# The down projection as seven Strassen products a chunk, with the sums of Wdown formed beside the first gate and up

### Which function is being tuned?

```python
x = layernorm(x + attention(x, Wqkv, Wproj))            # not touched
w_gu, w_down = dequant_fp4(...), dequant_fp4(...)       # int4 codes x fp16 scales, groups of 128
gate, up = split(x @ w_gu.T)                            # H = 2048, I = 5632
h = silu(gate) * up
y = h @ w_down.T                                        # [tokens, 5632] x [5632, 2048]
x = layernorm(x + y / sqrt(mean(y * y) + 1e-6))
```

### Which lines change?

The down projection of a chunk becomes one 2x2 Strassen multiplication in Winograd's form: token halves by halves of the contraction index on the left, halves of the contraction index by halves of the output columns on the right. Seven products of 2 column blocks x 4 token tiles x 22 contraction tiles replace eight of that size. `m2`, `m5` and `m1` start their PSUM banks anew; the others add to what stands there, after it was copied or added out. The four sums of Wdown are formed once: in the first gate and up, Wdown is loaded, summed in place on VectorE (22 units of 4 operations) and stored to a second scratch tensor. VectorE also forms four sums of h per chunk and adds `m1`, `m6` and `m7` to y, each from PSUM. Down weights come in pieces of 512 KB with runs of 2 KB, in a ring of six. X has a second buffer for chunk 1, and what is left of finishing chunk 0 follows the operations of the second gate and up, two pieces to an operation in the first eight and one after that.

```diff
+DOWN = ("m2", "m5", "m3", "m1", "m6", "m7", "m4")
+DOWN_FRESH = ("m2", "m5", "m1")
+PIECES = 6
+WD_RING = 6
+T_UNITS = 2 * DN_UT
+T_FIRST = 2
...
+def pe_down(t, S, M, ch, name, c):
...
+            for j in range(2):
+                mm = t.matmul(M.bank(4 * c + tt), left[ut][:, j, tt * 128:(tt + 1) * 128],
+                              w[:, ut % 2, j, :], start=(name in DOWN_FRESH and ut == 0 and j == 0),
+                              stop=(ut == DN_UT - 1 and j == 1), skip_group_check=True)
...
+        for name in DOWN:
+            for c in range(0 if ch == FCH - 1 and name == "m4" else 2):
+                pe_down(t, S, M, ch, name, c)
     pe_down_last(t, S, M)
...
+def dve_t_sums(v, S, M):
+
+    for n in range(T_UNITS):
+        low, high = M.wt[n % T_RING]
+        b11, b21, b12, b22 = (w[:, j:j + 2] for w in (low, high) for j in (0, 2))
+        v.wait_ge(S.t_in[0], 32 * (n + 1))
+        v.tensor_tensor(out=b11, in0=b12, in1=b11, op=ALU.subtract).then_inc(S.t_sum, 1)
+        yield
+        v.tensor_tensor(out=b12, in0=b22, in1=b12, op=ALU.subtract)
+        yield
+        v.wait_ge(S.t_sum, 3 * n + 1)
+        v.tensor_tensor(out=b22, in0=b22, in1=b11, op=ALU.subtract).then_inc(S.t_sum, 1)
+        yield
+        v.wait_ge(S.t_sum, 3 * n + 2)
+        v.tensor_tensor(out=b21, in0=b21, in1=b22, op=ALU.subtract).then_inc(S.t_sum, 1)
+        yield
...
-def dve_gate_up(v, S, M, g):
+def dve_gate_up(v, S, M, g, beside):
...
     v.tensor_tensor(out=tu, in0=a, in1=tu, op=ALU.add).then_inc(S.t_step, 1)
+    next(beside, None)
     v.wait_ge(S.m1_copied, g + 1)
     v.wait_ge(S.t_step, t_steps(g, "sum"))
     v.tensor_tensor(out=v1, in0=v1, in1=tu, op=ALU.subtract).then_inc(S.v_step, 1)
+    next(beside, None)
...
+def dve_h_sums(v, S, M, ch, k):
...
+    out, in0, in1, op = {1: (z1, a21, a22, ALU.add), 2: (z2, z1, a11, ALU.subtract),
+                         3: (a21, a11, a21, ALU.subtract), 4: (a12, a12, z2, ALU.subtract)}[k]
+    for ut in range(DN_UT):
+        tt = v.tensor_tensor(out=out[ut][:], in0=in0[ut][:], in1=in1[ut][:], op=op)
...
+def dve_y_add(v, S, M, ch, name, c):
...
+        v.tensor_tensor(out=y, in0=M.bank(4 * c + tt), in1=y, op=ALU.add).then_inc(S.y_added, 1)
...
+def dve_late_finish(v, S, M, rest):
+
+    yield from rest
+    for c in range(2):
+        dve_y_stats(v, S, M, 0, 2, c)
+        yield
+    yield from dve_finish(v, S, M, 1)
...
-    v.tensor_tensor(out=M.hy[:], in0=y,
...
+    v.scalar_tensor_tensor(out=M.hy[:], in0=y, scalar=1.0,
...
+                           accum_out=M.lastT[tt][:, 2 + oc:3 + oc]).then_inc(S.l_hy, 1)
...
-            dve_gate_up(v, S, M, ch * GU_OPS + op)
-            next(finish, None)
+            dve_gate_up(v, S, M, ch * GU_OPS + op, beside if ch == 0 and op >= T_FIRST else iter(()))
+            for _ in range(0 if ch == 0 and op < T_FIRST else 2 if ch == 0 or op < 8 else 1):
+                next(beside, None)
...
+            if ch == 0 and op < T_UNITS:
+                sp_t_load(y, S, M, op)
+            if ch == 0 and 0 <= op - T_FIRST - 1 < T_UNITS:
+                sp_t_store(y, S, M, op - T_FIRST - 1)
```

More of the change, by code:

```diff
@@ L233, in tiles_stored, with group, tile_end, piece_end @@
 def tiles_stored(r):
-    return 16 * (r // 2 + 1)
-def down_base(hf, oc):
-    return (hf * 4 + oc) * 14
+    return 32 * (r // 2 + 1)
+def group(ch, name, c):
+    return GROUPS * ch + 2 * DOWN.index(name) + c
+def tile_end(ch, name, c, tt):
+    return 9 * group(ch, name, c) + PIECES + tt
+def piece_end(ch, name, c, piece):
+    return 9 * group(ch, name, c) + (piece + 1 if piece < PIECES - 1 else 9)
+def product_end(ch, name):
+    return piece_end(ch, name, 1, PIECES - 1)
+def last_end(tt, c):
+    return 9 * group(FCH - 1, "m4", 0) + 2 * tt + c + 1
+def copied(ch, name, c, tt):
+    return 32 * ch + 8 * ("m2", "m5", "m3", "m4").index(name) + 4 * c + tt + 1
+def added(ch, name, c, tt):
+    return 24 * ch + 8 * ("m1", "m6", "m7").index(name) + 4 * c + tt + 1
+def h_summed(ch, k):
+    return 4 * ch + k
+def piece_of(n):
+    k, piece = divmod(n, PIECES)
+    return DOWN[k // 2], k % 2, piece
+def piece_buffer(ch, n):
+    last = PIECES * (GROUPS - 1)
+    if ch == FCH - 1 and last - PIECES <= n < last:
+        return None
+    return (n + 3 if ch < FCH - 1 and n >= last else n) % WD_RING
+def piece_loads(ch, n):
+    b = piece_buffer(ch, n)
+    return [(k, i) for k in range(ch + 1) for i in range(PIECES * GROUPS)
+            if (k, i) <= (ch, n) and piece_buffer(k, i) == b]
 ONE = """
@@ L358, in __init__, with h_place @@
-        self.res.append(at(t0 + 24576, "res3", [128, H], F32))
+        def h_place(ch, quad, ut):
+            if ch == 0:
+                return r1 + 22528 * quad + 2048 * ut
+            if ut < 3:
+                return r1 + 65536 + 6144 * quad + 2048 * ut
+            if ut < 7:
+                return (r3, r3 + 8192, q1, q1 + 8192)[quad] + 2048 * (ut - 3)
+            return (r3 + 16384, r3 + 24576, q1 + 16384, r1 + 57344)[quad] + 2048 * (ut - 7)
+        self.h = [[[at(h_place(ch, quad, ut), f"h{ch}_{quad}_{ut}", [128, 2, 512], BF16)
+                    for ut in range(DN_UT)] for quad in range(4)] for ch in range(FCH)]
@@ new lines, in __init__ @@
+        z2 = [w0 + 2048 * j for j in range(8)] + [t0 + 14336, t0 + 20480, t0 + 22528]
+        self.z1 = [[at(o + 2048 * ut, f"zone{j}_{ut}", [128, 2, 512], BF16) for ut in range(DN_UT)]
+                   for j, o in enumerate((q1, r1 + 32768))]
+        self.z2 = [at(o, f"ztwo{ut}", [128, 2, 512], BF16) for ut, o in enumerate(z2)]
+        self.wd = [at(o, f"wd{j}", [128, 2, 2, 512], BF16)
+                   for j, o in enumerate((t0 + 16384, r5, r5 + 4096, t0, t0 + 4096, t0 + 8192))]
+        self.wdx = [at(o, f"wdx{j}", [128, 2, 2, 512], BF16)
+                    for j, o in enumerate((w0, w0 + 4096, w0 + 8192, w0 + 12288, r1 + 65536, r1 + 69632))]
@@ new lines, in __init__ @@
+        self.wt = [[at(r1 + 22528 * j + 14336 + 4096 * k, f"wt{j}_{k}", [128, 4, 512], BF16)
+                    for k in range(2)] for j in range(T_RING)]
+        y_at = [[[r3 + 4096 * tt for tt in range(4)], [q1 + 4096 * tt for tt in range(4)],
+                 [q1 + 16384, q1 + 20480, r1 + 57344, r1 + 61440],
+                 [r3 + 16384 + 4096 * tt for tt in range(4)]],
+                [[r1 + 4096 * tt for tt in range(4)], [r1 + 32768 + 4096 * tt for tt in range(4)],
+                 [], [r1 + 16384 + 4096 * tt for tt in range(4)]]]
@@ L359, in __init__ @@
+        self.y = [[[at(o, f"y{ch}_{quad}_{tt}", [128, 1024], F32) for tt, o in enumerate(y_at[ch][quad])]
+                   for quad in range(4)] for ch in range(FCH)]
+        res_at = (t0 + 24576, q1 + 16384, r1 + 49152, *(r3 + 8192 * j for j in range(4)))
+        self.res_bufs = [at(o, f"res{j}", [128, H], F32) for j, o in enumerate(res_at)]
         self.h1b = [at(r5 + 4096 * j, f"h1b{j}", [128, H], F16) for j in range(2)]
@@ L365, in __init__ @@
         self.sgn = at(r4 + 26624, "sgn", [128, 1024], I32)
-        self.lastT = [at(r5 + 14048 + 64 * j, f"lastT{j}", [128, 16], F32) for j in range(4)]
+        self.lastT = [at(r5 + 10624 + 64 * j, f"lastT{j}", [128, 16], F32) for j in range(4)]
         self.hy = at(r5 + 12000, "hy", [128, 512], F32)
@@ L434, in quarter, with x_part, h_tile, down_operand @@
         return w[:, :, 2 * half:2 * half + 2, rows * 128:(rows + 1) * 128]
-    def x_part(self, half, block):
-        return self.X[:, 4 * block:4 * block + 4, 8 * half:8 * half + 8, :]
+    def x_part(self, ch, half, block):
+        return self.X[ch][:, 4 * block:4 * block + 4, 8 * half:8 * half + 8, :]
+    def h_tile(self, g, a):
+        ch, op = divmod(g, GU_OPS)
+        ut, j = divmod(op, 4)
+        return self.h[ch][2 * a + j // 2][ut][:, j % 2, :]
+    def down_operand(self, ch, name):
+        return {"m2": self.h[ch][1], "m5": self.z1[ch], "m3": self.h[ch][1], "m1": self.h[ch][0],
+                "m6": self.z2, "m7": self.h[ch][2], "m4": self.h[ch][3]}[name]
+    def down_weight(self, name, c):
+        src, oc, upper = {"m1": (self.d_wdn, c, 0), "m2": (self.d_wdn, c, 1),
+                          "m3": (self.d_wdn, 2 + c, 1), "m5": (self.d_wdt, c, 0),
+                          "m4": (self.d_wdt, c, 1), "m7": (self.d_wdt, 2 + c, 0),
+                          "m6": (self.d_wdt, 2 + c, 1)}[name]
+        return src[oc, :, :, 2 * upper:2 * upper + 2, :]
+    def res(self, r):
+        if r >= TILES - 4:
+            return self.res_bufs[3 + r - (TILES - 4)]
+        return self.res_bufs[{1: 1, 9: 2, 11: 2}.get(r, 0)]
+    def y_row(self, r):
+        ch, half, tt = r // 8, (r // 4) % 2, r % 4
+        return [self.y[ch][2 * half + k][tt] for k in range(2)]
 def pe_plain(t, S, M):
@@ L677, in pe_gate_up @@
     elif ch >= 1:
[L678 removed]
+        t.wait_ge(S.y_copied, copied(ch - 1, "m4", op, 3))
     elif op == 0:
@@ new lines, in pe_piece @@
+def pe_piece(t, S, M, ch, name, c, piece):
+    n = PIECES * (2 * DOWN.index(name) + c) + piece
```

(217 more changed lines are left out.)

244 lines of the change are left out of this document (98 added, 146 removed).

### What did one profiled run look like?

One profiled execution on the slowest core, in us unless ns is written; L12 is line 12 of the kernel. 1 busy time (PEld: TensorE's weight loads), 2 busy tenths in 40 slices (PEclk: granted clock), 3 DMA queues, 4 the chain that ended last, 5 costly groups with the idle time before them and its releaser, 6 DMA issues.

```text
span 3890.0 us, 83251 instructions; the slowest of 8 cores (3877.6 to 3890.0 us)
## 1 busy us (share of the span) xinstructions
PE 3830.9 (98%) x31745; PEld 2469.3 (63%) x31745; DVE 2295.9 (59%) x4109; ACT 1440.1 (37%) x1739; POOL 216.6 (6%) x409
## 2 busy tenths in 40 slices
PE   7999999999999999999999999999999999999998
PEld 5888888887888888888654444444444444444443
DVE  3467667675776766666157666666122686664036
ACT  0255555555555555666932211111000111111001
POOL 1100000000000000000000000000010000000010
PEclk9999999999999999999999999999999999999999
DMA  8778678687776757777555422222457242223474
GB/s 140 129 123 157 130 144 148 123 155 135 152 144 134 155 121 147 153 140 160 118 151 193 157 87 87 87 87 103 152 179 255 102 152 87 87 98 120 154 251 158
DMA packets 349401, 540.26 MB, mean 139 GB/s; under 512 B 184528, under 2 KB 263376, under 8 KB 327888
## 3 DMA queue, kind: packets, MB, share of 16 engines
q0 software_dynamic: 44352, 183.52, 27.8%
q1 hardware_dynamic: 301056, 329.84, 27.5%
q10 hardware_dynamic: 3600, 21.50, 1.4%
HBM read 572.52 MB, written 115.34 MB: 177 GB/s over the span
## 4 chain that ended last, share of the span: by engine, by line
PE 95%; DMA 2%; DVE 2%; issue 1%; ACT 0%; POOL 0%; DVEq 0%; ACTq 0%; POOLq 0%; SPq 0%
PE pJ L510 14%; PE pS L654 14%; PE pC L603 11%; PE pS L584 11%; PE pJ L520 10%; PE pC L654 8%; PE pS L726 8%; PE pJ L654 6%; PE pJ L626 6%; PE pJ L726 3%; PE pC L726 3%; DMA x<-xc 1%; DMA wraw_scr<-bits 1%; PE pJ L747 0%; PE pC L747 0%
## 5 line engine op out<-in xcount | busy, mean ns | idle before, releaser
L830 ACT ACTIVATE P<-pS 128x1024 bf16<-128x1024 f32 x1024 | 1037.4, 1027 | 494.5 <-PE pS L584 489.9
L603 PE MATMUL pC<-V,P 128*128 128x129 bf16 x8192 | 635.7, 221 | 9.2 <-DVE ctxg L1107 8.8
L584 PE MATMUL pS<-Q,K 128*128 128x512 bf16 x2048 | 611.1, 380 | 1.3 <-ACT P L830 1.0
L603 PEld LDWEIGHTS pC<-V,P 128*128 128x128 bf16 x8192 | 535.8, 98 | 43.3 <-issue 13.2
L510 PE MATMUL pJ<-x,wq 128*128 128x256 bf16 x2256 | 327.4, 273 | 5.4 <-DVE V L1026 2.4
L726 PE MATMUL pS<-wd,hffnT 128*128 128x512 bf16 x1408 | 305.2, 379 | 0.0
L510 PEld LDWEIGHTS pJ<-x,wq 128*128 128x128 bf16 x2256 | 212.7, 98 | 81.0 <-issue 9.7
L1286 DVE BATCH_NORM_STATS2 statY<-y 128x6 f32<-128x512 f32 x60 | 40.6, 691 | 350.8 <-ACT y L897 350.8
L726 PEld LDWEIGHTS pS<-wd,hffnT 128*128 128x128 bf16 x1408 | 137.8, 98 | 166.1
L1554 POOL DMA_DIRECT2D x<-xc x260 | 138.4, 534 | 1661.0 <-PE pJ L520 1601.3
L890 ACT ACTIVATE slo<-tu 128x512 bf16<-128x512 f32 x88 | 55.5, 631 | 471.6 <-DVE tu L1268 471.6
(11 more groups left out here) (185 smaller groups left out, 5368.2 us busy)
## 6 DMA issues: line engine op xcount, KB each, us to landing
x<-xc POOLq DMA_DIRECT2D x264, 512.0 KB, 7.3
wraw<-wraw_scr SPq DMA_DIRECT2D x88, 1024.0 KB, 4.8
wd<-wdn_scr SPq DMA_DIRECT2D x173, 512.0 KB, 3.3
wraw_scr<-bits SPq DMA_DIRECT2D x88, 512.0 KB, 5.6
wdn_scr<-bits SPq DMA_DIRECT2D x44, 512.0 KB, 5.1
T<-xrows SPq DMA_DIRECT2D x16, 1024.0 KB, 8.0
h_scr<-T ACTq DMA_DIRECT2D x16, 1024.0 KB, 6.0
res<-h_scr POOLq DMA_DIRECT2D x16, 1024.0 KB, 8.2
```

The costliest lines, as they stand in the source:

```text
L584: mm = t.matmul(M.pS[n % 2][:, h * 512:(h + 1) * 512], M.K[s % 2][:, l, kt * 128:(kt + 1) * 128], M.Q[s % 2][:, l, qc * 512:(qc + 1) * 512 ...
L603: mm = t.matmul(M.pC[:, o:o + 129], M.P[n % 3][:, h * 512 + qt * 128:h * 512 + (qt + 1) * 128], M.V[s % 2][:, 2 * p + h, l, :], start=(p = ...
L830: a.activation(out=M.P[n % 3][:], in_=M.pS[n % 2][:], func=AF.Exp, bias=0.0, scale=NORM).then_inc(S.exp_done, 1)
```

### What were the times without the change?

| what | us |
|---|---|
| lowest of 3 timed runs | 3890.67 |
| the profiled execution, its own time | 3891.57 |
| its span on the slowest core | 3890.0 |
| TensorE matmul busy | 3830.9 (98%) |
| VectorE busy | 2295.9 (59%) |
| ScalarE busy | 1440.1 (37%) |
| DMA, mean over the span | 139 GB/s |
| DMA, busiest of 40 slices | 255 GB/s |
| mean granted TensorE clock, slowest core | 0.995 |
| gate and up of chunk 0, chunk 1 start at | 2203, 3041 |
| down of chunk 0, chunk 1 start at | 2737, 3573 |
| last matmul ends | 3877 |

### What was expected?

The prediction took TensorE to set the time where the change acts. It summed 3891 - 76 (matmuls) + 12 (late finish) - 1 (end) = 3826 us, 1.7% less, range 3808 to 3852.

### Faster or slower?

Change in run time: -1.1%.

The changed kernel took 3840 to 3865 us, before it 3888 to 3896 us on the same chip: a ratio of 0.9894, 95% interval 0.987 to 0.9918, so 1.1% faster. The profiled execution took 3853.0 us, with a span of 3851.5 us on its slowest core, core 2; before it was core 3 with 3890.0 us. Runs that the chip's second state disturbed are left out of every comparison here.

A forecast was written before the change was run, and what follows sets the result against it.

The forecast's parts named there:

- The matmuls saved: Both down projections: seven products in place of eight, 2464 matmuls for 2816, take 2 x 37.99 = 76.0 us off the path.
- the late finish: Second gate and up: two pieces after each of the first eight operations delay the next sum and stop TensorE, together 12 us.
- seven terms: Second gate and up, TensorE stops from pairs beyond some 2.9 us: about 2.6, 1.6, 2.4, 1.4, 2.4, 0.8 and 1.4 us.
- if nothing new stops TensorE: Both down projections: condition on which 2 x 37.99 = 76.0 us leave the path.
- the traffic of the first gate and up: Transfers of 3 MB per 12.09 us, some 260 GB/s, near the page's busiest 255 GB/s; expected to fit, barely.
- they lie in the idle gaps, and fit: First gate and up: VectorE's 88 sums of Wdown, about 2.7 us an operation beside 8.3 us busy in 12.09, fit.
- The end: Kernel's end: shortens by under 1 us, as product and reduction of hy become one instruction.
- The strongest way to the other side: Added loads and stores delay raw weights some 4 us in 22 operations, smaller pieces starve products: about 3985 us; chance 0.04.

### Why was the prediction right about the matmuls and wrong about what stops them?

Forecast were 3826 us, 1.7% less, with a range of 3808 to 3852; measured were 3840 to 3865 us (eight runs, median 3848), 1.1% less (ratio 0.9894, 0.987 to 0.9918). That is less than 2%, as forecast, but four of the eight times lie above the range. The matmuls saved and the late finish were foreseen; two losses of 13.9 and 10.7 us stood in the sum at nothing.

- **Main cause of the outcome, forecast rightly.** Seven Strassen products in place of eight take 176 of 1408 matmuls, 37.99 us, from each chunk's down projection, where TensorE had no idle time: 2 x 37.99 = 76.0 us. (The forecast's 2464 and 2816 are the matmuls of both chunks.) The first down measured exactly its half, 303.9 to 265.9 us. The sums of h, the adds to y and the copies, all beside products of 38 us, left TensorE idle nowhere in it on the profiled core, and for 1.1 us at most on any core traced.
- **The late finish, forecast at 12 us, measured at 9.9.** The finish is what VectorE still has to do to the first chunk's rows. After each of the first eight operations of the second gate and up it now does two pieces of it, 3.8 to 5.4 us, and the next operation's sum (of the tiles a and tu, which TensorE needs for its product m4) comes late. On a core of a third chip TensorE stopped seven times, for 8.6 us, the longest 1.92; on the profiled core six times, for 7.0 us. Each stop costs 0.16 us more than its idle time, as a matmul's row is drawn 0.379 us long where the next one could start after 0.216, and two pulses at 0.81 of the clock took 1.8 us on the profiled core; with these both come to 9.7 to 9.8 us. With one piece an operation the stage went from 541.5 back to 531.8 us, and the waits were gone. The mechanism held, and the size was off: the forecast's seven terms add up to 12.6, not 12, and they let a pair longer than 2.9 us stop TensorE, where 3.1 us passed the first time and 3.3 us the other six.
- **One step that failed: "if nothing new stops TensorE" in the down projections.** The forecast had 38 us off each; the second gave 27.3, so 10.7 us of loss stood at nothing. The loads of the last product's first weights (the product m4) stood in SyncE's program behind six loads that wait for ring buffers, and so were issued at 3770.5 us, though the memory they go to was free since the product m6 had ended at 3751; and they came into the stretch in which finished rows and the last weights share the DMA engines (share 0.80 to 1.05 from 3760 to 3800 us), so that they landed in a median of 15.3 us. TensorE waited 6.4 and 0.6 us, and its next 22 matmuls took 7.36 us in place of 4.75, as the clock stood at half for 4.9 us. The forecast weighed the traffic of the first gate and up and not this one. With the loads issued as soon as m6 had ended, and nothing else changed, the second down came to 266.1 to 271.0 us; the slowest core's rest is a wait of 3.1 us at the product before, and the low clock behind it.
- **The other step that failed, and the larger loss: "they lie in the idle gaps, and fit".** The forecast put the 88 sums of Wdown on VectorE and their loads and stores at no cost in the first gate and up. For waits this was right: the sums and the 239 to 253 GB/s beside them made TensorE wait nowhere, and on two other chips the stage was 532.7 to 534.6 us with them, as with the sums or most of the transfers left out. But on the first chip the granted clock of die 0 fell to 0.94 (cores 2 and 3) and 0.97 (cores 0 and 1) from 2220 to 2480 us, in pulses of 4 to 6 us at 0.81 of the full 2.4 GHz, while TensorE was never idle and die 1 did the same work at 1.00. That cost the slowest core 13.9 us, the largest of the three losses. It was no single event: in all ten executions of the changed kernel compared on that chip die 0 has a mean clock of 0.983 to 0.994 and die 1 one of 0.995 to 0.998. Die 1 also says what the change gives without it: the median span of its cores went from 3880.9 to 3821.2 us, 59.7 us or 1.5% less, and on the third chip, without the fall, the ratio was 0.9853. Before the change the same stretch ran at 1.00 on die 0 too. So the fall in this stage took both the added work and that chip. Which of the two additions sets it off is open, as the runs that left out one of them met chips that don't fall at all. The trace leans to the traffic: on the slowest core each of the 17 pulses of the stage came behind 4 us in which its DMA engines' share was 0.88 to 1.00, but on core 0 two of 12 came behind 0.50 and 0.76, and pulses are found in attention before the change as well. The Trainium skill, TensorE: Matmul & The Clock Gate, Part 1, tells of a peak-current limiter that takes a whole die to 13/16 of the clock, 0.81, once three of its cores run dense matmuls. The level agrees with the 0.81 here. The rest does not, in these executions: all eight cores ran dense matmuls, at 1.00 in the first down projection; in the stage itself 0.81 and 0.99 lie 4 us apart; and cores 0 and 1 had 12 pulses where cores 2 and 3 of the same die had 17. The measurement decides; what is seen here is a limit that one die of one chip touches now and then.
- **The end.** Forecast was under 1 us less, as product and reduction of hy became one instruction; from the last matmul it is 13.4 us before and 13.8 after, so no gain shows.
- **The strongest way to the other side**, added transfers that delay the raw weights of the gate and up, did not come about: no wait for them is in the trace.

All in all 76.0 us went, 13.9, 9.9 and 10.7 came back, and 3 us lie in the start and the end of the two cores profiled: 38.5 us less. With one piece an operation and the earlier loads together the kernel took 3817.9 to 3822.5 us on a chip without the fall of the clock, ratio 0.981 (0.979 to 0.9829), against 0.9853 (0.983 to 0.9876) with neither. Each stage gave back there what it gave back alone (541.5 to 531.8 us, and 271.5 to 273.5 down to 266.1 to 272.3), so the two losses are separate.

### What carries over to other kernels?

Where one engine is busy all the time, a change that takes work from it is worth its matmuls to the tenth of a microsecond as long as nothing new stops it (38.0 us of the 38.0 forecast in the first down), and the forecast is decided by what the rebuilt surroundings give back: for each stretch ask what the helpers do in it, which result the busy engine needs first, and by when. A list of loads in one engine's program is a queue with a head: a load whose buffer is free waits behind one whose buffer is not (19.5 us here, from 3751 to 3770.5), so put it where its own condition is met. And take every measured ratio as that of a chip: here 14 us hung on one die.

### What did the runs show of the hardware?

- A granted clock below 1 without any idle time: 0.94 over 260 us on core 2 of one chip, made of pulses of 4 to 6 us at 0.81 with 1.00 between them, with VectorE at 83% and the DMA engines at 0.73. The cores of the chip's other die and two other chips gave 1.00 for the same work.
- An idle time costs more than itself. After 6.4 us without a matmul the next 22 took 7.36 us, where 22 take 4.75 otherwise. The Trainium skill, TensorE: Matmul & The Clock Gate, Part 1, has the array's clock at half after idle time until it has been busy for a while; the trace agrees, with a granted clock of 0.50 from 3796.3 to 3801.2 us and 0.99 behind it.
- SyncE's loads of 512 KB of down weights land in 3.3 us (median of 80) in the second down of the kernel before. After the change the five such loads for the last product's first weights, issued from 3770.5 us on, took 15.3 us (median), with the DMA engines' share at 0.98 to 1.05 from 3770 to 3800 us.
